# Newton steps moved to GpSimd, the third head's mask to ScalarE, and a new order at the seam of a Swin block

## The diff under test

1. The Newton step of norms 0 to 4 goes from DVE (three instructions) to POOL (four, `job_root`). Norm 5, like norm 6 before it, takes its root by `pow` on POOL, in two halves (`job_power`), now ahead of the centring; its guess on ACT is gone. The root of the very first norm stays on DVE.
2. `mask_k` on DVE does heads 0 and 1 (128x512 instead of 128x768). ACT writes the copy for head 2 (128x256, `last_head_k`), and the scores wait for both.
3. At the seam ACT loads the gelu table right after the last exponential and does the first gelu ahead of the last copies of turned probabilities, the two others right after them. PE does the first `fc2` and the two projections ahead of the second round's `fc1`. DVE adds the bias of fc2 and the first MLP output earlier.

```diff
@@ -176,6 +176,7 @@
         log_ok = sem("log_ok")
         guess_ok = sem("guess_ok")
         newton_step = sem("newton_step")
+        root_step = sem("root_step")
         rstd_ok = sem("rstd_ok")
         power_ok = sem("power_ok")
         first_normed_ok = sem("first_normed_ok")
@@ -191,6 +192,7 @@
         qk_ok = sem("qk_ok")
         mask_placed = sem("mask_placed")
         k_ok = sem("k_ok")
+        last_k_ok = sem("last_k_ok")
         v_mm = sem("v_mm")
         v_ok = sem("v_ok")
@@ -223,7 +225,8 @@
 
 
         NORM_STEPS = 10
-        LAST_NORM = 2 * BATCHES - 2
+        NORMS = 2 * BATCHES - 1
+        POWERS_FROM = NORMS - 2
 
         FIRST_STEPS = 7
@@ -393,13 +396,39 @@
             def job_centre(norm, w):
                 centre(pool, norm_source(norm), slice(WIN * w, WIN * w + WIN), small_step)
 
+            def job_root(norm):
+                guess, square, correction = (newton[:, f, :] for f in (1, 2, 3))
+
+                pool.wait_ge(guess_ok, norm + 2)
+                pool.tensor_tensor(square, guess, guess, ALU.mult).then_inc(root_step, 1)
+                pool.wait_ge(root_step, 3 * norm + 1)
+                pool.tensor_tensor(square, square, small[:, 7, :], ALU.mult).then_inc(root_step, 1)
+                pool.wait_ge(root_step, 3 * norm + 2)
+                pool.tensor_scalar(correction, square, -0.5, 1.5, ALU.mult, ALU.add).then_inc(root_step, 1)
+
+                pool.wait_ge(root_step, 3 * norm + 3)
+                if norm < BATCHES:
+                    wait(pool, normed_ok, 2 * norm)
+                else:
+                    pool.wait_ge(normed2_ok, 2 * (norm - BATCHES + 1))
+                pool.tensor_tensor(rstd[:, :], correction, guess, ALU.mult).then_inc(rstd_ok, 1)
+
+            def job_power(norm):
+
+                pool.wait_ge(small_step, NORM_STEPS * norm + 8)
+                pool.wait_ge(normed2_ok, 2 * (norm - BATCHES + 1))
+                for half in range(2):
+                    js = slice(HALF * half, HALF * half + HALF)
+                    pool.tensor_tensor(windows(rstd[:, :])[:, :, js], windows(small[:, 7, :])[:, :, js],
+                                       windows(minus_half[:, :])[:, :, js], ALU.pow).then_inc(power_ok, 1)
+
             def job_scale(norm, half):
 
                 pool.wait_ge(small_step, NORM_STEPS * norm + 10)
-                if norm < LAST_NORM:
+                if norm < POWERS_FROM:
                     pool.wait_ge(rstd_ok, norm + 2)
                 else:
-                    pool.wait_ge(power_ok, half + 1)
+                    pool.wait_ge(power_ok, 2 * (norm - POWERS_FROM) + half + 1)
                 if norm < BATCHES - 1:
                     n = norm + 1
@@ -426,6 +455,8 @@
 
             for n in range(BATCHES):
                 lower(PAIRS * n)
+                if n == 0:
+                    job_root(0)
                 job_scale(n, 0)
                 if n == 0:
                     job_scale(n, 1)
@@ -436,22 +467,16 @@
                 job_sums(n + 1)
                 job_centre(n + 1, 0)
                 lower(PAIRS * n + 3)
+                job_root(n + 1)
                 job_centre(n + 1, 1)
 
             for half in range(2):
                 job_scale(BATCHES, half)
-            for norm in range(BATCHES + 1, LAST_NORM + 1):
+            for norm in range(POWERS_FROM, NORMS):
                 job_sums(norm)
+                job_power(norm)
                 for w in range(2):
                     job_centre(norm, w)
-                if norm == LAST_NORM:
-
-                    pool.wait_ge(small_step, NORM_STEPS * norm + 8)
-                    pool.wait_ge(normed2_ok, 2 * BATCHES - 2)
-                    for half in range(2):
-                        js = slice(HALF * half, HALF * half + HALF)
-                        pool.tensor_tensor(windows(rstd[:, :])[:, :, js], windows(small[:, 7, :])[:, :, js],
-                                           windows(minus_half[:, :])[:, :, js], ALU.pow).then_inc(power_ok, 1)
                 for half in range(2):
                     job_scale(norm, half)
@@ -608,6 +633,7 @@
 
 
                 wait(pe, k_ok, p + 1)
+                wait(pe, last_k_ok, p + 1)
                 scores(p)
 
                 wait(pe, qk_ok, 2 * n + 1)
@@ -622,6 +648,7 @@
 
 
                 wait(pe, k_ok, p + 2)
+                wait(pe, last_k_ok, p + 2)
                 scores(p + 1)
                 if not first:
@@ -637,6 +664,7 @@
 
 
                 wait(pe, k_ok, p + 3)
+                wait(pe, last_k_ok, p + 3)
                 scores(p + 2)
                 if not last:
                     for half in range(2):
@@ -665,6 +693,7 @@
 
 
                 wait(pe, k_ok, p + 4)
+                wait(pe, last_k_ok, p + 4)
                 scores(p + 3)
                 if not last:
@@ -702,19 +731,20 @@
             wait(pe, heads_ok, pairs)
             turn_heads(single_ps, 1)
 
+            wait(pe, hidden_ok, CHUNKS)
+            fc2(0)
+
+            wait(pe, heads_t_ok, 2 * BATCHES)
+            project_heads(mixed_ps, 0)
+            project_heads(single_ps, 1)
+
             wait(pe, tokens2_t_ok, 2)
             wait(pe, tokens2_block_ok, 2)
             for chunk in range(CHUNKS):
                 fc1_chunk(1, 1, chunk)
 
-            wait(pe, heads_t_ok, 2 * BATCHES)
-            project_heads(mixed_ps, 0)
-            project_heads(single_ps, 1)
-
             wait(pe, normed2_ok, 3)
             turn_tokens2(2)
-            wait(pe, hidden_ok, CHUNKS)
-            fc2(0)
 
             for r in range(2, 2 * BATCHES):
                 half = r % 2
@@ -755,6 +785,12 @@
                 wait(act, qk_mm, part + 1)
                 act.activation(qk_t[:, part % 2, :, :, :, :].rearrange("p m r b t -> p b (m r) t"),
                                pair_ps[:, :, :].rearrange("p b (mr t) -> p b mr t", t=2 * TOK), ACT.Copy).then_inc(qk_ok, 1)
+
+
+            def last_head_k(part, pair):
+                act.activation(k_blocks[:, part % 2, pair, :, :, HEADS - 1, :].rearrange("p b e t -> p (b e) t"),
+                               qk_t[:, part % 2, 1, pair, :, :].rearrange("p b (e t) -> p (b e) t", e=2),
+                               ACT.Copy, scale=k_mask[:, HEADS - 1:HEADS]).then_inc(last_k_ok, 1)
 
 
             def v_out(part):
@@ -832,10 +868,14 @@
             act.wait_ge(first_qk_mm, 1)
             act.activation(qk_t[:, 0, :, 0, :, :].rearrange("p m b t -> p b m t"),
                            qk_of(probs_t_ps)[:, :, :, 0:2 * TOK], ACT.Copy).then_inc(first_qk_ok, 1)
+            act.wait_ge(first_qk_ok, 1)
+            last_head_k(0, 0)
             act.wait_ge(qk_mm, 1)
             act.activation(qk_t[:, 0, :, 1, :, :].rearrange("p m b t -> p b m t"),
                            qk_of(pair_ps)[:, :, :, 2 * TOK:UNITS * TOK], ACT.Copy).then_inc(qk_ok, 1)
 
+            act.wait_ge(qk_ok, 1)
+            last_head_k(0, 1)
             root_guess(0)
 
             for n in range(BATCHES):
@@ -851,6 +891,8 @@
                 v_out(2 * n)
                 probs_t_out(p, 0)
                 probs_t_out(p, 1)
+                wait(act, qk_ok, 2 * n + 2)
+                last_head_k(2 * n + 1, 0)
                 if not first:
                     heads_out(pair_ps[:, 0, :], 2 * n - 2)
                     heads_out(pair_ps[:, 1, :], 2 * n - 1)
@@ -859,6 +901,7 @@
                 v_out(2 * n + 1)
                 probs_t_out(p + 1, 0)
                 probs_t_out(p + 1, 1)
+                last_head_k(2 * n + 1, 1)
                 if not last:
                     for half in range(2):
@@ -872,8 +915,12 @@
                 exp(p + 2)
                 if not last:
                     qk_out(2 * n + 2)
+                    wait(act, qk_ok, 2 * n + 3)
+                    last_head_k(2 * n + 2, 0)
                 probs_t_out(p + 2, 0)
                 probs_t_out(p + 2, 1)
+                if not last:
+                    last_head_k(2 * n + 2, 1)
                 root_guess(n + 1)
                 if last:
@@ -881,17 +928,16 @@
                     heads_out(pair_ps[:, 1, :], 2 * n)
 
             exp(pairs - 1)
+
+            act.preload_act_table_set("gelu_and_others")
+            gelu(0, 0, 0)
             probs_t_out(pairs - 1, 0)
             probs_t_out(pairs - 1, 1)
+            gelu(0, 0, 1)
+            gelu(0, 0, 2)
 
             wait(act, turned2, 2)
             tokens2_out(1)
-
-            root_guess(back_norm(2))
-
-            act.preload_act_table_set("gelu_and_others")
-            for chunk in range(CHUNKS):
-                gelu(0, 0, chunk)
             heads_out(single_ps, 2 * BATCHES - 1)
             for chunk in range(CHUNKS):
                 gelu(1, 1, chunk)
@@ -943,25 +989,14 @@
             dve.tensor_tensor(variance, scaled, spread, ALU.add).then_inc(first_step, 1)
 
 
-            def newton_root(norm, root):
-                variance = small[:, 7, :] if norm >= 0 else first_small[:, FIRST_STEPS - 1, :]
```

(71 more changed lines are left out.)

## What the kernel has to compute

```
h = layernorm(x, g1, b1)                      # over 48 channels
windows of 64 tokens; q, k, v = h @ qkv_w + qkv_b
attn = softmax(q * 16**-0.5 @ k.T + rel_bias) # 64 x 64 for each head and window
x = x + (attn @ v) @ proj_w + proj_b
h2 = layernorm(x, g2, b2)
out = x + gelu(h2 @ fc1_w + fc1_b) @ fc2_w + fc2_b    # 48 -> 192 -> 48
```

## The kernel as it stood

| | |
|---|---|
| median of 3 runs | 135.93 us (135.49 to 136.53) |
| the profiled execution: its time / its span on the slowest core | 136.41 us / 134.6 us |
| spans of the 8 cores | 131.6 to 134.6 us |
| busy: PE / DVE / ACT / POOL | 112.3 (83%) / 104.2 (77%) / 81.5 (61%) / 66.4 us (49%) |
| `mask_k` on DVE, 128x768, x16 | 15.1 us, mean 945 ns |
| `top` on DVE: add and maximum, x16 each | 15.2 us and 15.3 us |
| `lower` on POOL, x16 | 23.6 us, mean 1472 ns, 28.2 us idle ahead of it, for DVE |
| copies of turned probabilities on ACT, 128x384, x32 | 13.9 us, mean 489 ns |

### One profiled run, no edit

How to read it: one execution, slowest core, us unless ns; L and a number is a source line. 1 busy time by engine, 2 the same in 40 slices (tenths; PEclk the granted TensorE clock), 3 DMA queues, 4 the chain that set the end, 5 groups by cost and what they waited for, 6 DMA issues and landing times. The chain is left out here.

```text
span 134.6 us, 4135 instructions; the slowest of 8 cores (131.6 to 134.6 us)
## 1 busy us (share of the span) xinstructions
PE 112.3 (83%) x1682; PEld 87.9 (65%) x1682; DVE 104.2 (77%) x282; ACT 81.5 (61%) x155; POOL 66.4 (49%) x120
## 2 busy tenths in 40 slices
PE   6587798993999999599999699876099499999991
PEld 3056566772589877487877577764069488888890
DVE  4892299999979999989999899999506966846711
ACT  3113437774287974588767499627874288778730
POOL 6165337286364477255791664885820599000000
PEclk9999999999599999999999999999658999999999
DMA  4999500000000000000000000000000021120113
GB/s 116 193 297 356 190 7 0 0 5 0 0 5 2 7 0 5 0 0 7 0 5 0 0 5 5 0 0 0 0 5 0 2 63 58 58 61 30 36 58 117
DMA packets 3346, 5.70 MB, mean 42 GB/s; under 512 B 256, under 2 KB 2688, under 8 KB 3200
## 3 DMA queue, kind: packets, MB, share of 16 engines
q1 hardware_dynamic: 3328, 5.45, 13.4%
HBM read 3.88 MB, written 1.57 MB: 40 GB/s over the span
## 5 line engine op out<-in xcount | busy, mean ns | idle before, releaser
L420 POOL TENSOR_TENSOR lowered<-biased,row_top 128x768 f32<-128x768 f32 x16 | 23.6, 1472 | 28.2 <-DVE row_top L1012 28.2
L776 ACT ACTIVATE probs<-lowered 128x768 f32<-128x768 f32 x16 | 13.5, 844 | 14.7 <-POOL lowered L420 14.6
L499 PE MATMUL scores_ps<-k_blocks,qk_t 64*64 64x192 f32 x256 | 15.4, 360 | 5.6 <-DVE k_blocks L997 5.6
L750 ACT ACTIVATE probs_t<-probs_t_ps 128x384 f32<-128x384 f32 x32 | 13.9, 489 | 7.3 <-PE probs_t_ps L513 7.1
L997 DVE TENSOR_TENSOR k_blocks<-qk_t,scores_ps 128x768 f32<-128x768 f32 x16 | 15.1, 945 | 3.4 <-ACT qk_t L833 3.4
L1007 DVE TENSOR_TENSOR biased<-scores_ps,other_weights 128x768 f32<-128x768 f32 x16 | 15.2, 952 | 2.9 <-PE scores_ps L499 2.9
L1012 DVE TENSOR_REDUCE row_top<-biased 128x12 f32<-128x768 f32 x16 | 15.3, 953 | 0.6
L577 PEld LDWEIGHTS probs_t_ps<-other_weights,hidden 128*64 128x64 f32 x384 | 13.3, 137 | 2.3 <-issue 2.3
L529 PE MATMUL mixed_ps<-v_blocks,probs_t 128*64 128x34 f32 x384 | 13.7, 222 | 1.2 <-ACT probs_t L750 1.2
L529 PEld LDWEIGHTS mixed_ps<-v_blocks,probs_t 128*64 128x64 f32 x384 | 13.0, 138 | 2.2 <-issue 1.1
L1036 DVE TENSOR_TENSOR tokens_both<-pair_ps,tokens_both 64x512 fp32r<-64x512 f32 x16 | 11.0, 689 | 4.2 <-ACT tokens_both L786 4.0
(11 more groups left out here) (99 smaller groups left out, 217.1 us busy)
## 6 DMA issues: line engine op xcount, KB each, us to landing
x<-x_back SPq DMA_DIRECT2D x1, 1536.0 KB, 12.6
out<-x SPq DMA_DIRECT2D x8, 192.0 KB, 2.0
x_in<-x_front SPq DMA_DIRECT2D x3, 384.0 KB, 8.9
other_weights<-other SPq DMA_DIRECT2D x1, 472.0 KB, 7.8
x_in<-x_front SPq DMA_DIRECT2D x2, 192.0 KB, 2.9
first_weights<-first SPq DMA_DIRECT2D x1, 241.5 KB, 5.4
```

The lines of the kernel that those rows point to most:

```text
L420: pool.tensor_tensor(lowered[:, p % 2, :, :], biased[:, p % 2, :, :], broadcast(row_top[:, p % 2, :], 2, TOK), ALU.subtract).then_inc(lowe ...
L499: mm = pe.matmul(scores_ps[TOK * b:TOK * b + TOK, a, at:at + HEADS * TOK], qk_t[rows, part, 0, pair, b, TOK * e:TOK * e + TOK], k_blocks[r ...
L750: act.activation(turned_probs_out(e), turned_probs(e), ACT.Copy).then_inc(probs_t_ok, 1)
L776: act.activation(probs[:, p % 2, :, :, :, :].rearrange("p e h a t -> p a (e h) t"), lowered[:, p % 2, :, :].rearrange("p (a eh) t -> p a e ...
```

## Timing with the edit

Faster: a run takes 6.0% less time than it did.

The changed kernel takes 127.69 us (median of 4 runs, 127.46 to 128.81), the kernel before beside it 136.23 us. The ratio is 0.940 (95% interval 0.931 to 0.949): 8.5 us or 6.0% less. Forecast were 128.6 us, 7.3 us less.

A forecast was written before the change was run, and what follows sets the result against it. VectorE was taken to pace the attention loop before the change and TensorE to bind after it. From 135.9 us, minus 4.8 (loop), plus 0.5 (first batch), minus 3.0 (seam) gave 128.6 us, range 126.0 to 132.0 us.

The forecast's parts named there:

- VectorE paces the loop: Attention loop before the change: in 17.0 us, about one batch, VectorE is busy 16.15 us and TensorE 15.38 us.
- 2.8 us was forecast: Attention loop: VectorE work taken away per batch, a Newton root plus about 1.1 us of masks, some 2.8 us.
- 4.3 us net in the loop: Attention loop: 1.2 us gained in each of four batches, 4.8 us, less 0.5 us at the first batch.
- even 1.2 us per batch: Attention loop: each of four batches gets 1.2 us shorter, within TensorE's own slack of 1.6 us per batch.
- ScalarE's new copies take some of it: Attention loop: extra ScalarE copies ahead of the turned probabilities take some of TensorE's 1.6 us slack per batch.
- 0.5 us lost in the first batch: First batch of the loop: the root now stands between the first two subtractions on GpSimd, costing 0.5 us.
- The seam's 3 us: Seam between attention loop and MLP rounds: earlier table load and new order, against a slower root, gain 3 us net.
- the second power of 3.28 us: Seam: a 3.28 us GpSimd power replaces about 1.8 us on VectorE, ahead of the centring, holding round two's tokens.
- The way in which it might have ended slower: Loop and seam: GpSimd's roots and powers and ScalarE's copies eat the loop's gain, delay the seam; slower by over 1%: 0.03.
- its 137.5 us: Whole kernel: about 137.5 us if GpSimd's and ScalarE's added work eats the loop's gain and delays the seam.

## Looking back

### Why the prediction was right in the whole, and where its steps were off

The kernel went from 136.23 to 127.69 us, 8.5 us less, where 7.3 us less was forecast. **The main cause is that VectorE, which set the pace of the attention loop, was relieved of the Newton steps.** With only these put back on VectorE the kernel took 132.6 us, ratio 0.972 against 0.940, so they carry 4.3 us. With only the mask put back it took 130.5 us (2.0 us), with only the seam put back 129.6 us (1.2 us, hardly more than the noise). These shares go by the ratios, as the kernel before took 136.55 us beside those runs; they add up to 7.5 of 8.5 us, and each is measured with the two others in place. The other order of steps agrees: the new seam alone took 135.7 us, ratio 0.994, and with the Newton steps moved too 130.5 us, ratio 0.954, 5.3 us less, 4.2 us of it in the loop. Below, the loop is the stretch from the first to the last subtraction on GpSimd, the seam that from there to the first matmul of MLP round 2, and the rounds the rest.

1. **VectorE paces the loop: right.** Before, it waited 1.8 us in 68 us of loop, and TensorE waited 4.7 us for its mask; after, VectorE waits 6.0 us in 62.7 us, and TensorE no longer for the mask. A batch (the third) needed 17.22 us of VectorE in 18.1 us before and 14.73 us in 16.8 us after, 2.5 us less where 2.8 us was forecast. The batch got 1.3 us shorter and not 2.5, as forecast too (1.2 us): TensorE, busy 16.25 of 16.8 us, now binds.
2. **4.3 us net in the loop: about right, a little low.** On cores with the full clock the loop went from 67.4 to 62.7 us, 4.7 us. Where the clock had fallen in the loop before, it was up to 5.4 us. But the even 1.2 us per batch was not what happened: the four batches gave 1.8, 1.1, 1.3 and 0.5 us, and that the sum came out so near is in part luck.
3. **ScalarE's new copies take some of it: right.** One copy per batch, 0.51 us, stood ahead of the turned probabilities and held TensorE 0.54 us. With it moved behind them the loop took 61.6 instead of 62.7 us, and the kernel's ratio went from 0.939 to 0.926, some 1.8 us; what it gained beyond the loop's 1.1 us is open.
4. **0.5 us lost in the first batch: missed.** The second subtraction came 4.26 instead of 3.89 us after the first, but the whole first batch went from 18.6 to 16.9 us on most cores: no loss is left at the end of the batch.
5. **The seam's 3 us: too much, for two errors that worked against each other.** The forecast set the second power of 3.28 us on the path, as holding back the tokens of round two. That was a misreading: norm 5 serves rounds 4 and 5. Its scaled tokens were ready between 94.5 and 95.3 us, and TensorE turned those of round 4 at 101.66 us, so this cost nothing. The root that it replaced took 1.3 us of VectorE there (95.31 to 96.60 us), and not 1.8. The new order shrank the seam's stretch by 3.3 us (18.8 to 15.5 us).
6. **Two terms that the sum did not have.** First, the relief of VectorE reached into the seam, where the roots of norms 4 and 5 had stood in its list: with the old order kept, that stretch still went from 20.0 to 18.8 us (part of it may be clock, as its lower level lasted 3.4 us on seven cores and had lasted 6.8 us on six). Second, the mask's share, once the Newton steps are moved, went mostly with the clock. In a loop at the full clock the split is worth 0.6 us (63.25 to 62.7 us); but with the whole mask on VectorE TensorE waited 1.28 us for it in the first batch, right behind another idle time of 0.81 us, and on six of eight cores the clock fell for 3.4 us and the loop took 64.8 to 65.1 us. With both parts in place it did not fall between 22 and 50 us on any of 40 profiled cores. That the idle times bring the fall is argued and not shown. With the Newton steps still on VectorE, the split gave more, 67.4 to 65.7 us in the loop, 1.7 us at the full clock. So the forecast's total was nearer than its seam term by luck: what was missing on one side stood in for what was too much on the other.

The way in which it might have ended slower, that the small steps on GpSimd and the copies on ScalarE eat the loop's gain, happened only in the 1.1 us of the loop in point 3; its 137.5 us was not worked out from rows. GpSimd took the four Newton steps, 0.22 us each, in time in which it had waited 3.17 us for VectorE.

The table load before took 1.28 us, and the first gelu began 0.01 us behind it. The Trainium skill, in ScalarE: Activation LUTs, "What ACT_TABLE_LOAD costs", has the same 1283 ns for the load, and about 1380 ns more for a drain. The trace agrees with the first and not with the second: from the end of the root guess to the gelu it was 1.3 us in all, and the measurement decides.

### What to carry to other kernels

Small steps in the list of the engine that sets the pace can cost several times what they take alone: three steps of 0.17 us took up to 1.8 us beside a busy GpSimd, and with the mask split they waited another 1.1 us for ScalarE in two batches. Moving five such roots to an engine that waits anyway gave 4.3 us. Before pricing a step that is moved ahead, follow its result by number to its reader, as a power that was priced at 3.3 us had over six microseconds of room. And when a new order shortens a stretch but leaves TensorE idle in it, look for the clock right behind: filling 2.1 of 2.65 idle us with matmuls of zeros was worth 1.5 us.

### What the runs showed of the hardware

- A step of 16 elements per partition on VectorE takes 0.17 us alone, but up to 1.07 us beside a GpSimd instruction that reads SBUF, and it then ends within 0.04 us of that one's end. Before, the first step ran from 69.61 to 70.45 us while `lower` on GpSimd ran from 68.95 to 70.42, and the second from 70.48 to 71.23 while the centring ran from 70.38 to 71.21. With the mask split and the steps on VectorE the first ended at 69.44 us, GpSimd's centring at 69.41 us, and the two steps behind it took 0.17 us. The 768-element mask, which reads one operand from PSUM, took 942 to 954 ns in all 16 cases, 15 of them beside `lower`. The Trainium skill, in SBUF — State Buffer, "SBUF: two separate sides", says that a VectorE instruction with two SBUF inputs and a GpSimd instruction that reads SBUF take one shared pair of ports in turn, each for its whole length. The trace agrees in both halves: the Newton steps read two SBUF operands and waited, the mask reads one and did not. No run here varied the operands' place alone.
- After idle times of 0.81 and 1.28 us close together, with the whole mask on VectorE and the Newton steps moved, TensorE's granted clock was at its lower level for 3.4 us on six of eight cores, and their loop took 1.5 to 1.8 us longer than 63.25 us. After one of 2.65 us it was so on four of eight cores of the changed kernel and on five when it was profiled again. The others of the same run stayed at the upper level, and with 2.1 of the 2.65 us filled all eight did.
